# A DLRM tower in 64 chunks: layer one's matmuls moved to the head of each TensorE phase, and a second pair of products split with its low half added by a DMA

## The edit

`PE_ORDER` puts pairs 0 and 1 near the end, and TensorE's phase begins with both layer-one pairs and `apart16`, then the two passes from `zs` of pairs 0 and 1. Pair 1 leaves the plain fp32 kind and joins `SUMMED`, so it gets an own 128 x 2048 part of `zs`, a ScalarE activation, and an adding DMA of 1 MB per chunk. On the SyncE queue the first half of `x1_arr` is issued ahead of the rot tiles and the second half stays ahead of tile 2. VectorE makes layer one's second tile before pair 1's products; ScalarE makes `relu1` ahead of `high(0)`.

```diff
--- before.py
+++ after.py
@@ -42,15 +42,15 @@
 
 
 
-SUMMED = (0,)
+SUMMED = (0, 1)
 SPLIT = (3, 5, 7)
-PE_ORDER = (1, 2, 3, 4, 5, 6, 0, 7)
+PE_ORDER = (2, 3, 4, 5, 6, 0, 1, 7)
 PARTED = SUMMED + SPLIT
 FULL = tuple(p for p in range(PAIRS2) if p not in PARTED)
 NS, ND = len(SPLIT), len(SUMMED)
 SLOTS = 2
 TOP_STEPS = 7
-X1_BEFORE = 2
+X1_BEFORE = (0, 2)
 
 SLOT1 = (2, 3)
 SLOT2 = (0, 1, 4, 5, 2, 3, 5, 4)
@@ -210,18 +210,20 @@
             def load_rot(i, k, t):
                 sp.dma_start(rot[:, k % 2, t, :], window(i, k, 4 * t)).then_inc(rot_here[k % 2][t // 2], 16)
 
-            def spread_x1(i, k):
-
-                sp.wait_ge(x1_ready, 2 * i + k + 1)
-                if exists(i, k, 2):
-                    sp.wait_ge(z2_ready, PAIRS2 * (2 * i + k - 1))
+            def spread_x1(i, k, order):
+
                 s = k % 2
-                for u in range(2):
-                    sp.dma_start(x1_arr[:, s, u, :], repeated(u, 0, 32)).then_inc(x1_arr_here[s][0], 16)
-                for r in range(2):
+                if order == 0:
+                    if exists(i, k, 2):
+                        sp.wait_ge(z2_ready, PAIRS2 * (2 * i + k - 1))
+                    sp.wait_ge(x1_ready, 2 * i + k + 1)
                     for u in range(2):
-                        sp.dma_start(x1_arr[64 * r:64 * r + 64, s, 2 + u, :],
-                                     repeated(u, 16 * (1 - r), 16)).then_inc(x1_arr_here[s][1], 16)
+                        sp.dma_start(x1_arr[:, s, u, :], repeated(u, 0, 32)).then_inc(x1_arr_here[s][0], 16)
+                else:
+                    for r in range(2):
+                        for u in range(2):
+                            sp.dma_start(x1_arr[64 * r:64 * r + 64, s, 2 + u, :],
+                                         repeated(u, 16 * (1 - r), 16)).then_inc(x1_arr_here[s][1], 16)
 
 
             sp.wait_ge(rows_here, 16 * JG)
@@ -252,18 +254,20 @@
                 load_apart(i, k + 2)
                 for t in range(4):
 
-                    if t == X1_BEFORE:
-                        spread_x1(i, k + 1)
+                    if t in X1_BEFORE:
+                        spread_x1(i, k + 1, X1_BEFORE.index(t))
                     sp.wait_ge(z2_ready, PAIRS2 * (2 * i + k) + TILE_READ[t])
                     load_rot(i, k + 2, t)
 
-            spread_x1(0, 0)
+            for order in range(2):
+                spread_x1(0, 0, order)
             phase(0, 0)
             phase(0, 1)
             with sp.Fori(1, LOOPS) as i:
                 phase(i, 0)
                 phase(i, 1)
-            spread_x1(LOOPS, 1)
+            for order in range(2):
+                spread_x1(LOOPS, 1, order)
             sp.wait_ge(z2_ready, PAIRS2 * (CH - 1))
             for dst, src in ((wt1a_sb, wt1a), (wt1b_sb, wt1b), (wt2_sb, wt2)):
                 sp.dma_start(dst, src).then_inc(top_here, 16)
@@ -425,9 +429,6 @@
                 if p in SUMMED:
                     if exists(i, k, 1):
                         dve.wait_ge(summed_here[SUMMED.index(p)], 16 * (2 * i + k))
-                elif p == 1:
-                    if exists(i, k, 1):
-                        dve.wait_ge(mm2_done, done - PAIRS2 + PE_DONE[1])
                 elif p == 2:
                     if exists(i, k, 1):
                         dve.wait_ge(low_ready, NS * (2 * i + k - 1) + SPLIT.index(7) + 1)
@@ -464,8 +465,8 @@
                     low(i, k - 1, 2)
                 products16(i, k + 1)
                 products1(i, k + 1, 0)
+                products1(i, k + 1, 1)
                 products2(i, k, 1)
-                products1(i, k + 1, 1)
                 products2(i, k, 2)
                 products2(i, k, 3)
                 products2(i, k, 4)
@@ -567,12 +568,13 @@
                 act.activation(zs[:, d, :, :], z[:, SLOT2[p], :, :], ACT.Copy, scale=-1.0).then_inc(minus_ready, 1)
 
             def phase(i, k):
+                high16(i, k + 1)
                 minus(i, k, 0)
-                high16(i, k + 1)
                 if exists(i, k, 1):
                     sum2(i, k - 1)
+                minus(i, k, 1)
+                relu1(i, k + 1)
                 high(i, k, 0)
-                relu1(i, k + 1)
                 sum1_begin(i, k + 1)
                 high(i, k, 1)
                 sum1_end(i, k + 1)
@@ -591,6 +593,7 @@
             phase(LOOPS, 0)
             minus(LOOPS, 1, 0)
             sum2(LOOPS, 0)
+            minus(LOOPS, 1, 1)
             for n in range(NS):
                 high(LOOPS, 1, n)
 
@@ -679,11 +682,11 @@
 
             def phase(i, k):
                 pair1(i, k + 1, 0)
-                pair2_minus(i, k, 0)
-                pair2(i, k, PE_ORDER[0])
                 pair1(i, k + 1, 1)
                 apart16(i, k + 1)
-                for p in PE_ORDER[1:]:
+                for d in range(ND):
+                    pair2_minus(i, k, d)
+                for p in PE_ORDER:
                     pair2(i, k, p)
 
             pe.wait_ge(w1_ready, 1)
@@ -697,18 +700,19 @@
             apart16(0, 0)
             pair1(0, 1, 0)
             keep_awake(2)
-            pair2_minus(0, 0, 0)
-            pair2(0, 0, PE_ORDER[0])
             pair1(0, 1, 1)
             apart16(0, 1)
-            for p in PE_ORDER[1:]:
+            for d in range(ND):
+                pair2_minus(0, 0, d)
+            for p in PE_ORDER:
                 pair2(0, 0, p)
             phase(0, 1)
             with pe.Fori(1, LOOPS) as i:
                 phase(i, 0)
                 phase(i, 1)
             phase(LOOPS, 0)
-            pair2_minus(LOOPS, 1, 0)
+            for d in range(ND):
+                pair2_minus(LOOPS, 1, d)
             for p in PE_ORDER:
                 pair2(LOOPS, 1, p)
```

## The computation

```python
e = jnp.stack([tbl_0[ids[:, 0]], ..., tbl_31[ids[:, 31]]], axis=1)   # 1024 x 32 x 64

def _cin_layer(h, h0, W, b):
    Hn = h.shape[1]
    Mn = h0.shape[1]
    Wr = W.reshape(W.shape[0], Hn, Mn)
    x = jnp.einsum('bhd,bmd,ohm->bod', h, h0, Wr) + b[None, :, None]
    return jax.nn.relu(x)

h0 = e
x1 = _cin_layer(h0, h0, W1, b1)            # W1: 128 x (32*32)
next_hidden = x1[:, :64]
direct1 = x1[:, 64:]
direct2 = _cin_layer(next_hidden, h0, W2, b2)   # W2: 128 x (64*32)
z = jnp.sum(jnp.concatenate([direct1, direct2], axis=1), axis=-1)
h = jnp.concatenate([z.reshape(z.shape[0], -1), dense_ctx], axis=1)
h = jnp.maximum(h @ W_top1 + b_top1, 0.0)
h = jnp.maximum(h @ W_top2 + b_top2, 0.0)
y = h @ W_top3
```

## The kernel as it stood

| | |
|---|---|
| time, median of 3 runs | 2172.09 us (2171.31 to 2173.1) |
| the profiled execution's own time | 2178.57 us |
| its span | 2176.9 us |
| PE (TensorE matmul) busy | 2119.0 us, 97% |
| DVE (VectorE) busy | 1934.5 us, 89% |
| ACT (ScalarE) busy | 1350.3 us, 62% |
| DMA queue q1 (SyncE's) | 322.24 MB, 56.8% of 16 engines' span |
| DMA queue q0 (GpSimd's) | 104.51 MB, 22.7% |
| DVE L457, `z<-x_arr,rot`, 512 times | mean 2285 ns |
| ACT L567, `zs<-z`, 64 times | mean 1920 ns |
| idle of DVE ahead of L457, released by DMA x_arr<-x | 71.9 us |

### Profiler output for the unedited kernel

The page is one execution under the profiler, slowest core; times in us unless marked ns, Lnnn a source line. Parts: engine busy times, 40 slices in busy tenths (PEclk is TensorE's granted clock), DMA queues, the critical chain, the costliest instruction groups (busy, mean ns, idle before and its releaser), DMA issues.

```text
span 2176.9 us, 24873 instructions
## 1 busy us (share of the span) xinstructions
PE 2119.0 (97%) x6364; PEld 1199.8 (55%) x6364; DVE 1934.5 (89%) x912; ACT 1350.3 (62%) x4751; POOL 842.0 (39%) x707
## 2 busy tenths in 40 slices
PE   3999999999999999999999999999999999999998
PEld 1455555555555555555555555555555555555554
DVE  2899999999998999989999999999999999988991
ACT  1466666666666666666666666666666766666653
POOL 4334434434534434434434434434434434433100
PEclk8899999999999999999999999999999999999999
DMA  6788888878878778878889788878778888878860
GB/s 199 170 203 217 203 196 209 209 190 224 202 187 208 195 192 221 200 193 207 204 196 218 196 199 213 206 194 220 205 194 216 203 200 209 207 188 204 200 146 0
DMA packets 124158, 426.90 MB, mean 196 GB/s; under 512 B 25601, under 2 KB 25985, under 8 KB 115826
## 3 DMA queue, kind: packets, MB, share of 16 engines
q1 hardware_dynamic: 92562, 322.24, 56.8%
q0 software_dynamic: 31584, 104.51, 22.7%
HBM read 195.97 MB, written 12.60 MB: 96 GB/s over the span
## 4 chain that ended last, share of the span: by engine, by line
PE 84%; DMA 6%; DVE 3%; SPq 3%; issue 2%; ACT 1%; POOL 1%; DVEq 0%; ACTq 0%; POOLq 0%
PE ps L642 61%; PE ps L623 20%; DMA x_arr<-x 4%; SPq L223 2%; PE ps L633 1%; DVE z L411 1%; DMA z_parts<-leftover 1%; DVE z_low L419 1%; POOL gathered L292 1%; DVE leftover L396 1%; ACT x L514 1%; DMA rot<-field_rows 1%; PE ps L732 1%; SPq L220 0%; PE ps L726 0%
## 5 line engine op out<-in xcount | busy, mean ns | idle before, releaser
L457 DVE TENSOR_TENSOR z<-x_arr,rot 128x2048 f32<-128x2048 f32 x512 | 1153.7, 2285 | 81.2 <-DMA x_arr<-x 71.9
L642 PE MATMUL ps<-z,w_sb 128*128 128x512 f32 x2048 | 920.1, 592 | 0.0
L642 PEld LDWEIGHTS ps<-z,w_sb 128*128 128x128 f32 x2048 | 387.7, 189 | 391.6 <-issue 368.2
L521 ACT ACTIVATE ps<-ps,b_sb 128x64 f32<-128x64 f32 x2048 | 588.2, 303 | 13.8 <-PE ps L642 7.0
L292 POOL DMA_INDIRECT gathered<-in_table,row_no x256 | 522.5, 2041 | 73.0 <-issue 68.5
L559 ACT ACTIVATE z_high<-z 128x2048 fp32r<-128x2048 f32 x192 | 370.2, 1928 | 252.8 <-DVE z L457 247.8
L419 DVE TENSOR_TENSOR z_low<-z,z_high 128x2048 fp32r<-128x2048 f32 x192 | 439.1, 2287 | 87.6 <-ACT z_high L559 87.6
L623 PE MATMUL ps<-z,w_sb 128*128 128x512 f32 x1024 | 465.0, 597 | 23.4 <-DVE z L411 23.2
L521 ACT ACTIVATION_READ_ACCUMULATOR ps<-ps,b_sb 128x1 f32 x2048 | 468.9, 229 | 0.0
L306 POOL DMA_DIRECT2D gates<-ids_sb x128 | 66.5, 519 | 983.6 <-ACT z_parts L505 649.2
L623 PEld LDWEIGHTS ps<-z,w_sb 128*128 128x128 f32 x1024 | 193.9, 191 | 251.9 <-issue 215.7
(11 more groups left out here) (45 smaller groups left out, 955.4 us busy)
## 6 DMA issues: line engine op xcount, KB each, us to landing
rot<-field_rows SPq DMA_DIRECT2D x256, 512.0 KB, 7.1
x_arr<-x SPq DMA_DIRECT2D x128, 512.0 KB, 7.6
x_arr<-x SPq DMA_DIRECT2D x256, 256.0 KB, 6.1
zs<-z POOLq DMA_DIRECT2D x64, 1024.0 KB, 10.8
fields<-field_rows SPq DMA_DIRECT2D x63, 512.0 KB, 4.1
leftover<-field_rows SPq DMA_DIRECT2D x64, 256.0 KB
z_parts<-leftover POOLq DMA_DIRECT2D x64, 256.0 KB, 3.6
field_rows<-gathered POOLq DMA_DIRECT2D x62, 128.0 KB, 4.7
```

The costliest lines, as they stand in the source:

```text
L457: dve.tensor_tensor(z[:, SLOT2[p], :, :], x1_arr[:, k, 2 * ARR[p]:2 * ARR[p] + 2, :], rot[:, k, TILE[p]:TILE[p] + 1, :].to_broadcast([P, 2 ...
L521: last = act.activation(ps[rows, half, at:at + D], ps[rows, half, at:at + D], ACT.Relu, bias=bias[rows, :], accum_out=sums[rows, e:e + 1])
L642: last = pe.matmul(ps2[k % 2][:, half, :], w[:, a, :], tile[:, a, half * HALF:(half + 1) * HALF], start=(begin and a == 0 and m == 0), sto ...
```

## Timing with the edit

The edit cost 25.6% of the run time.

The changed kernel takes 2726.32 us, the median of four runs (2723.35 to 2734.43), against 2172.6 us before: a ratio of 1.2556, 95% interval 1.2528 to 1.2583. That is 554 us, or 8.7 us for each of 64 phases, on the side that the prediction held for less likely, and far outside its range.

What follows compares the result with a forecast made beforehand. The prediction took TensorE, busy 97% of the span, to bound the kernel: 2172 us, minus 41 for a cheaper pair 1, plus 14 of waits for the second sum, gives 2145 us, 8 times in 10 between 2126 and 2195.

Steps and rivals of the forecast that it cites:

- the side that the prediction held for less likely: Whole kernel: the change makes it slower, chance 0.22, against 0.72 for faster by over 0.2%.
- That removes 0.64 us from each of 64 phases, 41 us.: TensorE, pair 1: six fp32r steps of 2.80 us replace a plain fp32 pair of 3.44 us.
- The loop gets shorter too, [...] so it stops being a limit.: Loop from layer one through relu1, x_arr and products back: pair 0's two passes and pair 1, 5.3 us, leave it.
- ScalarE's extra 1.92 us fits.: ScalarE: second minus tile ready about 8.8 us into the phase, before TensorE asks for it at 9.7.
- The DMA engines come to some 31 to 32 us of a phase of 32.1.: DMA queues: about 27 us of work a phase, plus 1 MB of adding DMA, sized from q0's 5.3 us.
- The second transfer [...] lands about 29 us into the phase: Second adding DMA: queues behind the first and lands just when TensorE wants its sum.
- 0.2 us of waits: TensorE: wait per phase for the second sum, counted as 14 us in all.
- 1 us beyond the 0.64 saved: Second sum's lateness in the DMA saturation case, for which the time was given as about 2195 us.
- If the second sum lands 1 us or more late.: DMA saturation, strongest way to slower: second sum late each phase by the queue's length, gain gone, about 2195 us.

## Looking back

### Why the prediction was wrong

**The main cause.** The changed kernel is 554 us slower because the traffic on the 16 DMA engines got larger and more bunched, in a schedule whose loops through transfers had next to no slack for it. Two parts of it are measured. With pair 1 plain again and the new order kept, the kernel took 2491.1 us, so the order costs 14% and the second pair 235 us more. With pair 1 summed but only an eighth of its adding DMA's bytes moved (one run), it took 2475.3 us, so that second part is the bytes. Of the order's part, 136 us came off when, in the kernel with one summed pair and the old SyncE queue, pair 0's two first passes were put back between the two layer-one pairs (2496.0 to 2360.4 us); the adding DMA's time to land fell with it from 17.7 to 8.8 us.

**"That removes 0.64 us from each of 64 phases, 41 us."** The durations held (two fp32r instructions still take 0.46 us, a plain pair 3.6 us by its record in both kernels), but the gain was counted as time on the premise that TensorE bounds the kernel. After the change TensorE is busy 83% of the span, and the phase is set by a loop through SyncE's issues and the rot tiles.

**"The loop gets shorter too, [...] so it stops being a limit."** This is the step that failed first. The prediction followed one loop, layer one to x_arr to layer one, saw 5.3 us leave it, and never asked where the moved work went. The two passes that stood between the layer-one pairs now stand behind both and behind apart16, and the adding DMA is issued only after them. This closes a loop through pair 0's sum: 9.07 us of TensorE (third pass, pair 1, pair 7), 6.87 (both layer-one pairs), 0.47 (apart16), 1.89 (the two passes), the gate (a tiny transfer that GpSimd issues first), and 18.59 us of transfer, 38.1 us in all, measured with one summed pair and the old SyncE queue. It also makes two bursts meet. Before, the adding DMA was issued 7.3 us ahead of x_arr; after, 1.8 us behind it, and both run with the rot tiles. With the new SyncE queue the chain of waits goes through the rot tiles instead: with one summed pair they took 13.3 us to land instead of the 7.1 before, and in the full change 14.9 us. There the loop is the second layer-one tile and pair, apart16 and relu1 (7.75 us), SyncE's issues (20.35 us) and the last rot tile (12.13 us), 40.4 us with the short steps between. The prediction did not look at the rot tiles' deadline at all.

**The SyncE queue's new order** did nothing to the time: alone in the kernel before it measured 2177.4 us (ratio 1.0008, interval 0.9993 to 1.0024), and taken out of the new order with one summed pair 2496.0 against 2491.1. With two summed pairs it was not taken out.

**"ScalarE's extra 1.92 us fits."** The busy time fits, ScalarE is at 54%. But the order puts high(0), the high part of the first split pair, behind relu1. Once the other loops were relieved, at 2360.4 us, the chain of waits ran through relu1, high(0) and the low part, with a phase of 34.82 us. That this order makes up the last 186 us down to the kernel before is read from that chain; no run put it back, nor VectorE's new order by itself.

**"The DMA engines come to some 31 to 32 us of a phase of 32.1."** The term was mis-sized, and the limit misread. Measured were 33.7 us, more than the phase that was forecast: q0 went from 494 us (22.7% of 2176.9) to 880 us (32.3% of 2723.8), 6.0 us a phase more, where the estimate had 4 to 5. And the engines were never filled to 100% of a phase, because the loops leave them without work: 27.0 of 32.5 us before, and after the change 0.00 and 0.19 busy in two 3 us stretches of a phase. 33.7 us of work and these two holes, 5.4 us, make 39.1 of the 41.0 us that the phase measured. A second adding DMA of the same size put into the kernel before, in its old order, cost 457 us (one run): x_arr's part of the loop went from 9.64 to 15.25 us. There pair 0's sum waited for both transfers, so it is not quite the second pair; still, by this run the order left alone would not have saved the 41 us.

**"The second transfer [...] lands about 29 us into the phase"**, with 0.2 us of waits for it. In the phase whose first layer-one pair starts at 1004.77 it landed about 36 us in, TensorE idled 6.15 us for it, and over the run TensorE waited 376.5 us for sums, 5.9 us a phase. The sum had two slips of its own that did not decide anything: 0.2 us in 64 phases are 13 us and not 14, and the 2195 us given for "1 us beyond the 0.64 saved" are 1 us of lateness in all (2172 - 41 + 64), where 1 us beyond would be 2236.

**"If the second sum lands 1 us or more late."** This way to the other side had the right resource and the wrong path, and at 2195 us a price far too small. TensorE does wait for the sums, but with them asked for 2.8 us later the kernel took 2752.5 us (one run), no less: the wait is a consequence. Giving pair 0's products a second tile, which takes away VectorE's wait of 329 us for the adding DMA in the new order with one summed pair, made it slower, 2590.4 us.

### What to carry to other kernels

When a phase is closed by loops through DMAs, write down every loop that the new order makes, with each transfer's landing time as it will be among its new neighbours, not the one that a profile shows among the old ones. Moving the instruction that a long transfer waits for can cost its shift, and again what the transfer now collides with (here 136 us for both together). A chain of waits in a profile names one loop; check it against the waits in the kernel before building on it. And at 80% busy DMA engines in a periodic schedule, count a megabyte more a phase as time, not as slack; read holes in their busy share as part of the period.

### What the runs showed of the hardware

- An adding DMA is dear. The records of its 8 KB packets have a mean of 687 ns after (648 before), those of the 4 KB packets of the SyncE queue 258 ns (250). So 1 MB of adding, 128 packets, takes 5.5 us of all 16 engines, and the same bytes in the SyncE queue's packets would take 4.1 us (an estimate from 256 packets of 258 ns).
- The two queues' shares did not follow what the kernel waited for. From 1024 to 1027 us q0 took 72.3% of the engines and q1 25.7%, while SyncE's issue at 1021.08 took 4.36 us. By the Trainium skill, DMA: Bandwidth & Descriptors, section "Queues, rings and completion order", each engine goes round-robin over the queues it has work for, a whole packet of one before it turns to the next. The trace agrees in direction: the queue whose packet records are longer (687 ns against 258, 2.7 times) had 2.8 times the time. That these records are the units of the turn is assumed, not shown.
- The engines' busy share is no measure of bytes: 0.93 busy at 106 GB/s from 1017 to 1020 us, just behind x_arr's issue, when nearly all of it was the SyncE queue's, and 0.94 at 268 GB/s twenty microseconds later.
- SyncE's issues get long while its earlier transfers are under way: the four issues of x_arr's second half took 7.13 us in one phase after, 9.44 us in one of the kernel before, and 16.68 us in one with the old queue in the new order, against 0.54 us for the issue at 1010.07, when the engines had nothing to do. So it is not new with the change; what is new is that this stands ahead of the rot tiles on the loop.
- TensorE's waits can cost twice. After 6.15 us idle the granted clock stood at 0.50, the 1.2 GHz level, and the next four fp32r instructions took 2.07 us instead of 1.32; with two tiles in turn for pair 0's products, a plain pair after 3.03 us idle took 5.40 us instead of 3.60, at a granted clock of 0.58 in its first 2 us.
